# Routed experts in blocks of 256 slots, with all expert weights split once ahead of them

## The diff under test

Blocks of the routed stage have 256 slots instead of 512 (RT = 2 tiles of 128, RB = 256), and there are NRB = (8192 - 8) // 256 + 8 = 39 of them. All raw weights of the 8 experts are split once, in the shared-expert stage: behind each of its 32 tiles ScalarE makes the high half of one chunk (1,024 columns of w13 and 256 of w2) and VectorE the low half, in a ring of two chunk buffers that SP loads from the raw weights and stores, both halves, to two new tensors in HBM. A routed block loads the two halves of its expert from there, 16 KB a row in each of two w13 transfers and 8 KB a row of w2, into one of two buffers. The splits are gone from the routed stage. Its tiles are taken in pairs: a matmul of the first projection has 256 columns, one PSUM bank holds two tiles' outputs, and the operations of VectorE and ScalarE behind it cover both tiles. The back projection of a block runs inside the next block, and its results are taken one block later still. Rows in and results out have three buffers instead of two. The routed stage's loops are unrolled.

```diff
@@ -30,7 +30,11 @@
+RT = 2
+RB = RT * P
+NRB = (TOPK * B * S - E) // RB + E
+NFIT = (B * S + RB - 1) // RB
+CW = KT * 4 * P + D
...
@@ -1244,14 +1253,46 @@
+        chunk = ctx.enter_context(nc.sbuf_tensor("chunk", [P, 2, 2, CW], F32))
...
+                def load_chunk(k):
+                    e, j = k // NJ, k % NJ
+                    if k >= 2:
+                        sp.wait_ge(s_cst[k % 2], 32 * (k // 2))
+                    sp.dma_start(chunk[:, k % 2, 1, 0:W], a["w13"][k * P:(k + 1) * P, :]).then_inc(s_raw[k % 2], 16)
+                    sp.dma_start(chunk[:, k % 2, 1, W:CW], a["w2"][e * P:(e + 1) * P, j * D:(j + 1) * D]).then_inc(s_raw[k % 2], 16)
+                def store_chunk(k):
+                    e, j = k // NJ, k % NJ
+                    rows = slice(e * P, (e + 1) * P)
+                    sp.wait_ge(s_clo, k + 1)
+                    sp.dma_start(scratch["w13_split"][rows, 2 * W * j:2 * W * (j + 1)].rearrange("p (v c) -> p v c", v=2),
+                                 chunk[:, k % 2, :, 0:W]).then_inc(s_cst[k % 2], 16)
+                    sp.dma_start(scratch["w2_split"][rows, 2 * D * j:2 * D * (j + 1)].rearrange("p (v c) -> p v c", v=2),
+                                 chunk[:, k % 2, :, W:CW]).then_inc(s_cst[k % 2], 16)
+                def store_rows(i):
+                    sp.dma_start(scratch["h_acc"][i * BLK:(i + 1) * BLK, :].rearrange("(t p) d -> p t d", p=P), chip.h[:, BT * i:BT * (i + 1)]).then_inc(s_h0, 16)
+                load_chunk(0)
+                load_chunk(1)
+                for k in range(NC):
+                    store_chunk(k)
+                    if k + 2 < NC:
+                        load_chunk(k + 2)
+                    if k % NJ == NJ - 2 and k >= NJ:
+                        store_rows(k // NJ - 1)
+                    if k == 5 * NJ:
+                        sp.wait_ge(s_sent, 16 * TOPK * NT)
+                        sp.dma_start(route.token[:], scratch["slots"].rearrange("(n p) v -> p n v", p=P)).then_inc(s_tab, 16)
...
@@ -1278,13 +1319,16 @@
+                def tiles(i, first=False, second=False):
+                    for j in range(NJ):
+                        act_tile(act, u, s, i, j, bias, first, second)
+                        act.wait_ge(s_raw[j % 2], 32 * (NJ // 2 * i + j // 2 + 1))
+                        act.activation(chunk[:, j % 2, 0].bitcast(F32R), chunk[:, j % 2, 1], ACT.Copy).then_inc(s_chi, 1)
...
@@ -1302,6 +1346,8 @@
                         dve_tile(dve, u, s, i, j, bias, first)
+                        dve.wait_ge(s_chi, NJ * i + j + 1)
+                        dve.tensor_tensor(chunk[:, j % 2, 1].bitcast(F32R), chunk[:, j % 2, 1], chunk[:, j % 2, 0], ALU.subtract).then_inc(s_clo, 1)
...
+    RING = 3
+        w13 = [sb(f"w13_r{r}", [P, NJ, 2, KT, 4 * P]) for r in range(2)]
+        w2 = [sb(f"w2_r{r}", [P, NJ, 2, D]) for r in range(2)]
+        p_y = [ps(f"p_y_r{r}", [P, RT, D]) for r in range(2)]
+        s_w13 = [[sem(f"w13_loaded{r}_{t}") for t in range(NT2)] for r in range(2)]
+        s_w2 = [sem(f"w2_loaded{r}") for r in range(2)]
...
+                def load_w13(n, t):
+                    e = sp.value_load(route.expert[0:1, n:n + 1], min_val=0, max_val=E - 1)
+                    if n >= 2:
+                        sp.wait_ge(s_ph, 2 * NT2 * (n - 2) + 2 * t + 2)
+                    sp.dma_start(w13[n % 2][:, 2 * t:2 * t + 2].rearrange("p j v k c -> p (j v k c)"),
+                                 scratch["w13_split"][ds(e * P, P), 4 * W * t:4 * W * (t + 1)]).then_inc(s_w13[n % 2][t], 16)
+                def load_up_biases(n):
+                    e = sp.value_load(route.expert[0:1, n:n + 1], min_val=0, max_val=E - 1)
+                    if n >= 2:
+                        sp.wait_ge(s_st, 4 * NT2 * (n - 1))
+                    sp.dma_start(b13[:, n % 2], a["b13"][ds(e * P, P), :]).then_inc(s_b13[n % 2], 16)
+                def load_w2(n):
+                    e = sp.value_load(route.expert[0:1, n:n + 1], min_val=0, max_val=E - 1)
+                    if n >= 2:
+                        sp.wait_ge(s_dn[NT2 - 1], n - 1)
+                    sp.dma_start(w2[n % 2][:].rearrange("p j v d -> p (j v d)"), scratch["w2_split"][ds(e * P, P), :]).then_inc(s_w2[n % 2], 16)
+                    if n >= 2:
+                        sp.wait_ge(s_out, RT * (n - 1))
+                    sp.dma_start(b2[:, n % 2], a["b_out"][ds(e * P, P), :]).then_inc(s_b2[n % 2], 16)
+                for n in range(NRB):
+                    for t in range(NT2):
+                        load_w13(n, t)
+                    load_up_biases(n)
+                    if n:
+                        load_w2(n - 1)
+                load_w2(NRB - 1)
...
                 def gather(n):
+                    if n >= RING:
+                        pool.wait_ge(s_tr, n - RING + 1)
+                    for t in range(RT):
+                        pool.indirect_dma_start(x_in[:, n % RING, t], None, scratch["xn"],
+                                                bass.IndirectOffsetOnAxis(ap=route.token[:, RT * n + t, 0:1], axis=0)).then_inc(s_x[n % RING], 16)
                 def add_rows(n):
+                    pool.wait_ge(s_ys, RT * (n + 1))
                     if n:
+                        pool.wait_ge(s_y[(n - 1) % RING], 16 * RT * ((n - 1) // RING + 1))
+                    for t in range(RT):
+                        pool.indirect_dma_start(scratch["h_acc"], bass.IndirectOffsetOnAxis(ap=route.token[:, RT * n + t, 0:1], axis=0),
+                                                y_out[:, n % RING, t], None, compute_op=ALU.add).then_inc(s_y[n % RING], 16)
+                for n in range(RING):
+                    gather(n)
                 for n in range(NRB):
+                    if n + RING < NRB:
+                        gather(n + RING)
+                    if n:
+                        add_rows(n - 1)
+                add_rows(NRB - 1)
+                pool.wait_ge(s_y[(NRB - 1) % RING], 16 * RT * ((NRB - 1) // RING + 1))
...
+                def half(n, i, parity, t, hf, first):
+                    if not (first and t == 0):
+                        pe.wait_ge(s_st, 2 * (2 * NT2 * n + 2 * t + hf - 1))
+                    for c in range(2):
+                        for q, out in ((2 * hf, p1[hf]), (2 * hf + 1, p3[hf])):
+                            w = w13[parity][:, 2 * t + c].bitcast(F32R)
+                            mm = split_matmuls(pe, out[:, c], [(w[:, 0, k, q * P:(q + 1) * P], w[:, 1, k, q * P:(q + 1) * P]) for k in range(KT)],
+                                               [(x_hi[:, parity, k], x_lo[:, parity, k]) for k in range(KT)])
+                    mm.then_inc(s_ph, 1)
...
+                def body(n, first=False, last=False):
+                    i, parity = n // 2, n % 2
+                    pe.wait_ge(s_xl, n + 1)
+                    for t in range(NT2):
+                        pe.wait_ge(s_w13[parity][t], 16 * (i + 1))
+                        for hf in range(2):
+                            half(n, i, parity, t, hf, first)
+                        if not first:
+                            down(n - 1, (n - 1) // 2, 1 - parity, t, n <= 2)
+                        if t == 0 and not last:
+                            transposes(n + 1, (n + 1) % RING, (n + 1) // RING)
+                transposes(0, 0, 0, first=True)
+                for n in range(NRB):
+                    body(n, n == 0, n == NRB - 1)
...
+                def results(n):
+                    dve.wait_ge(s_dn[NT2 - 1], n + 1)
+                    dve.wait_ge(s_b2[n % 2], 16 * (n // 2 + 1))
+                    if n >= RING:
+                        dve.wait_ge(s_y[n % RING], 16 * RT * (n // RING))
+                    for r in range(RT):
+                        dve.tensor_tensor(y_out[:, n % RING, r], p_y[n % 2][:, r], b2[:, n % 2], ALU.add).then_inc(s_out, 1)
...
+                        if t == 0 and not last:
+                            rows(n + 1, 1 - parity)
+                        if t == 0 and n >= 2:
+                            results(n - 2)
...
@@ -2651,7 +2751,9 @@
-               "slots": nc.dram_tensor("slot_list", (NRB * BLK, 2), U32, kind="Internal").ap()}
+               "w13_split": nc.dram_tensor("w13_split", (E * P, NJ * 2 * KT * 4 * P), F32, kind="Internal").ap(),
+               "w2_split": nc.dram_tensor("w2_split", (E * P, NJ * 2 * D), F32, kind="Internal").ap(),
+               "slots": nc.dram_tensor("slot_list", (NRB * RB, 2), U32, kind="Internal").ap()}
```

More of the change, by code:

```diff
@@ L1255, in _ @@
+                store_rows(NB - 1)
+                for r in range(2):
+                    sp.wait_ge(s_cst[r], 32 * (NC // 2))
                 sp.wait_ge(s_tab, 16)
@@ L1350, in _ @@
             def _(sp):
[L1352 to L1372, removed]
@@ L1415, in transposes @@
+                def transposes(n, ring, turn, first=False):
+                    pe.wait_ge(s_x[ring], 16 * RT * (turn + 1))
                     if not first:
```

(50 more changed lines are left out.)

276 lines of the change are left out of this document (129 added, 147 removed).

## The computation

```python
def swiglu(x):
    g = jnp.minimum(x[..., ::2], LIMIT)
    l = jnp.clip(x[..., 1::2], -LIMIT, LIMIT)
    return g * jax.nn.sigmoid(ALPHA * g) * (l + 1.0)
...
def body(acc, p):
    ew1, eb1, ew3, eb3, ew2, eb2, ce = p
    h = swiglu((xt @ ew1 + eb1) * (xt @ ew3 + eb3))
    return (acc + ce[:, None] * (h @ ew2 + eb2), None)
routed, _ = jax.lax.scan(body, jnp.zeros_like(xt), (w1, b1, w3, b3, w2, b2, comb.T))
shared = swiglu((xt @ sw1 + sb1) * (xt @ sw3 + sb3)) @ sw2 + sb2
return (routed + shared).reshape(b, s, d)
```

## Where the time went without the edit

| what | value |
|---|---|
| median of three runs | 2261.88 us (2261.02 to 2266.56) |
| the profiled execution: its time, its span | 2262.76 us, 2260.9 us |
| shared-expert stage, second part | 533.5 to 769.6 us |
| routed stage, first weight load to the next stage's first load | 771.15 to 1505.52 us |
| PE, DVE, ACT, POOL busy over the span | 75%, 76%, 47%, 28% |
| DMA traffic over the span | 132.45 MB, mean 59 GB/s |

### One profiled run, no edit

The page is one execution under the profiler, slowest core; times in us unless marked ns, Lnnn a source line. Parts: engine busy times, 40 slices in busy tenths (PEclk is TensorE's granted clock), DMA queues, the critical chain, the costliest instruction groups (busy, mean ns, idle before and its releaser), DMA issues. The chain is left out here.

```text
span 2260.9 us, 29211 instructions
## 1 busy us (share of the span) xinstructions
PE 1705.2 (75%) x8484; PEld 1380.8 (61%) x8484; DVE 1728.1 (76%) x3152; ACT 1073.1 (47%) x1705; POOL 625.6 (28%) x455
## 2 busy tenths in 40 slices
PE   0046666435999699999999999927998489993876
PEld 0035555434888588888888888823454377883765
DVE  8948999654777578888888888846999477766787
ACT  0017665212333255555555555526887355542554
POOL 0204434104700213344433334320000133311553
PEclk9987776557999799999999999968999699996998
DMA  4320000111020334445544444340000100001001
GB/s 132 111 87 1 0 0 0 51 40 38 1 39 19 112 106 121 127 121 135 126 125 123 120 129 119 89 112 1 0 0 0 42 1 0 0 0 39 19 19 38
DMA packets 88122, 132.45 MB, mean 59 GB/s; under 512 B 26224, under 2 KB 67696, under 8 KB 86912
## 3 DMA queue, kind: packets, MB, share of 16 engines
q1 hardware_dynamic: 68352, 107.57, 15.4%
q0 software_dynamic: 19712, 24.20, 6.0%
HBM read 101.78 MB, written 30.04 MB: 58 GB/s over the span
## 5 line engine op out<-in xcount | busy, mean ns | idle before, releaser
L100 PE MATMUL p_r<-xs_hi,w_hi_r 128*128 128x512 f32 x736 | 295.5, 401 | 28.4 <-DVE g_r L1181 25.4
L102 PE MATMUL p_r<-xs_hi,w_lo_r 128*128 128x512 f32 x736 | 291.8, 396 | 0.0
L101 PE MATMUL p_r<-xs_lo,w_hi_r 128*128 128x512 f32 x736 | 291.3, 396 | 0.0
L1397 POOL DMA_INDIRECT h_acc<-y_out,slot_token x92 | 145.1, 1577 | 437.9 <-ACT y_out L1462 416.9
L100 PEld LDWEIGHTS p_r<-xs_hi,w_hi_r 128*128 128x128 f32 x736 | 139.4, 189 | 61.6 <-DVE g_r L1181 28.1
L1720 PE MATMUL p_j<-xa,wm_f 128*128 128x512 f32 (+1 forms) x384 | 169.8, 600 | 0.9 <-ACT gate L1804 0.9
L1389 POOL DMA_INDIRECT x_in<-token_rows,slot_token x92 | 113.2, 1230 | 180.3 <-POOLq L1204 150.1
L102 PEld LDWEIGHTS p_r<-xs_hi,w_lo_r 128*128 128x128 f32 x736 | 139.1, 189 | 32.4
L101 PEld LDWEIGHTS p_r<-xs_lo,w_hi_r 128*128 128x128 f32 x736 | 139.6, 190 | 28.7
L1157 ACT ACTIVATE lin_r<-p_r,b 128x512 f32<-128x512 f32 x184 | 124.5, 677 | 45.9 <-PE p_r L102 41.4
L1166 ACT ACTIVATE sg_r<-g_r 128x512 f32<-128x512 f32 x92 | 58.2, 633 | 182.9 <-DVE g_r L1183 182.9
(11 more groups left out here) (390 smaller groups left out, 5210.0 us busy)
## 6 DMA issues: line engine op xcount, KB each, us to landing
w_raw<-in_w SPq DMA_DIRECT2D x115, 512.0 KB, 3.6
h<-in_x SPq DMA_DIRECT2D x4, 1024.0 KB, 7.9
h_rows<-h SPq DMA_DIRECT2D x4, 1024.0 KB, 3.9
h<-h_rows SPq DMA_DIRECT2D x4, 1024.0 KB, 5.1
token_rows<-xn_rows SPq DMA_DIRECT2D x8, 512.0 KB, 3.0
h_acc<-h SPq DMA_DIRECT2D x8, 512.0 KB, 2.9
h<-h_acc SPq DMA_DIRECT2D x8, 512.0 KB, 8.7
out_h<-h SPq DMA_DIRECT2D x8, 512.0 KB, 2.9
```

The source lines that it names most:

```text
L100: pe.matmul(out, w_hi, m_hi, start=(first and k == 0), stop=False)
L101: pe.matmul(out, w_hi, m_lo, start=False, stop=False)
L102: mm = pe.matmul(out, w_lo, m_hi, start=False, stop=(last and k == n - 1))
L1397: pool.indirect_dma_start(scratch["h_acc"], bass.IndirectOffsetOnAxis(ap=route.token[:, BT * n + t, 0:1], axis=0), y_out[:, n % 2, t], Non ...
```

## Measured

The edit saved 2.3% of the run time.

| | kernel before | kernel after |
|---|---|---|
| median in the same comparison | 2262.81 us (2261.02 to 2266.56) | 2211.14 us (2207.87 to 2212.85) |
| ratio, 95% interval | | 0.9768 (0.9751 to 0.9785) |
| span of the profiled execution | 2260.9 us | 2206.1 us |
| up to the routed stage's first weight load | 771.15 us | 843.91 us (+72.8) |
| from there to the next stage's first load | 734.4 us | 606.7 us (-127.6) |

The measured time, 2211 us where 2194 was forecast, lies in the forecast's own range. The two terms behind it miss: the shared stage was to cost 8 us and cost about 73 (1.5 of these ahead of its first matmul), and the routed stage was to give 75.9 and gave 127.6. The misses, +65 and -52, nearly cancel.

A forecast was written before the change was run, and what follows sets the result against it. The prediction took PE to bound the kernel before and DMA the routed stage after. 2262.8 + 8 (shared stage) - 75.9 (routed stage) = 2194.9 us profiled, 2194 median; own range about 2163 to 2233, with rivals 2145 to 2300.

The forecast's parts named there:

- PE's pace: Rival, routed stage: loads faster than 456 GB/s hide DMA, PE sets the pace; stage 608 us, total 2143 us; chance 0.11.
- the chunk ring: Rival, shared-expert stage: chunk loads and stores wait for each other on SP, 9 us a chunk, total 2238 us; chance 0.12.
- PE after the change: Routed stage: PE's matmuls and transposes take 14.8 us a block of 256 slots, 577 us for 39 blocks.
- DMA after the change: Routed stage: weights at 400 GB/s take 13.1 us a block, engines are busy 16.4 us, so the bound moves to DMA.
- q0's: Routed stage: term for gathers and adds, 5.83 us for 512 slots, so 2.92 us of engine time a block.
- D: Routed stage: time a block keeps the sixteen DMA engines busy, weights plus biases plus gathers and adds; taken as 16.4 us.
- The start's wait for the first gather: Routed stage's start: 10 us in which PE waited before the change, taken as covered because weights load meanwhile.
- the 307 of the half-idle stage: Price of SP's transfers in the steady routed stage before, 307 GB/s, 17.1 us of weights a block; read as upper bound.
- The shared stage: Shared-expert stage: added chunk splits mostly hidden behind PE, +8 us, from bounds of 0 and +20.
- the ring's sum: Shared-expert stage: a chunk's load, store, issues and splits take 12.6 us of the two-buffer ring's 14.76, slack 2.2.
- The adds' chain: Rival, routed stage: each block's adds wait for the previous block's, 19.0 us a block, total 2295 us; 0.19 with low price.
- Nothing for the gate stage and the clock: Gate stage's larger table and longer code taken at nothing, bounds 0 and +3 us; PE's clock taken to stay at 1.00.

The follow-up runs named there:

- the run with two targets: Changed kernel with the adds of even blocks sent to a second HBM tensor, so an add waits for that of two blocks before; 2207.68 us, ratio 0.9758.

## Afterwards

### Why the prediction came out right, and where it was wrong

The time came out near by luck: two misses of opposite sign, and two of the rivals, PE's pace and the chunk ring, were each nearer to what happened in their stage than the forecast was.

**PE after the change: right.** 14.8 us a block were worked out from the pitches, and 14.67 measured. DVE off the path: right (326 of 460 us). Of the 127.6 us that the routed stage gave, about 93 are PE's smaller work (23 x 28.9 less 39 x 14.67) and about 32 the waits between PE's matmuls that went (1.5 us in each block before, 0.08 now). Which part of the change took these waits away no run shows, as its parts were not run one by one.

**DMA after the change: one term wrong, and with it the sentence that the bound moves clear of PE to DMA.** 400 GB/s was well chosen; the term that failed is q0's. I priced it by its share of the engines' time, 2.92 us a block, and added it to the weights. Measured, all traffic together runs at 400 GB/s, q0's 16.26 MB of 183.5 among it, so its 0.52 MB a block cost 1.3 us, and D is 13.1 + 0.39 + 1.3 = 14.8, not 16.4: hardly above PE's 14.67. The measured 14.75 is 1.65 less than 16.4, 64 us over 39 blocks, of which 52 show. The rest went at the ends: 606.7 - 39 x 14.75 = 31.5 us, where 18.9 were worked out. The start's wait for the first gather had been called covered, since weights load meanwhile. That would help a stage that goes at the weights' pace; here PE's work sets it as much, and PE stood idle until 8.9 us after SP's first load:

```profile
852.77 1.12 PE L1516 MATMUL p_t_r<-ident,x_in 128*128 128x128 f32 x4 [15.38 <-DMA x_in<-token_rows,slot_token]
```

So the stage went as the first rival, PE's pace, had it: 608 us were worked out for it, with that start, and 606.7 measured. Its condition, weights faster than 456 GB/s, was wrong for the same reason as the forecast; its remark that q0's share may be waiting, not work, was the point. Of the prices, the image load's 426 GB/s was nearer than the 307 of the half-idle stage.

The Trainium skill, "DMA: Bandwidth & Descriptors" (section "Specifications"), has a limit of about 358 GB/s from HBM for one core. 399 to 401 held for 460 us in three kernels here, on one core, so for this kernel it is no limit.

**The shared stage: wrong.** DVE's and ACT's operations cost what was worked out, 1.49 and 1.27 us, and PE's cover was there. What failed is the ring's sum, 12.6 us in 14.76 with 2.2 of slack. It let loads and stores of two chunks overlap, while SP's order lets one store be under way at a time: a store of 1 MB lands in 5.9 us behind the scatter, in the changed kernel as in the run with the scatter later, and the issues of a store and a load add 1.7, where 4.4 had been taken for the store from the earlier trace rows. It also took tiles as 7.38 us, the stage's length over 32, where they came every 6.96. The ring's rival named the order and priced it at 9 us a chunk; 8.10 were measured without the scatter. Neither had the scatter's 44 us: it stood in the kernel before as well, where little else used the engines (a share of 0.10 in the earlier trace rows). What did come as expected in kind is PE's wait for the results at a block's end, 0.5 to 1 us forecast and 15.9 / 6 = 2.6 measured. And the forecast's own range, 2163 to 2233, left the shared stage's bounds out, though it says that it has them: with 0 and +20 it would be 2155 to 2245.

**The adds' chain: its place was seen, its price not.** The adds land in 11.7 us, where 3.3 + 12 had been taken for them, GpSimd waits for nearly each, and yet the run with two targets shows it off the path. The Trainium skill, "DMA: Bandwidth & Descriptors" (section "Queues, rings and completion order"), has an engine finish a whole packet before it turns to another queue. Gathers do land later here, 9.8 us rather than 3.3; but with a sixth less traffic the adds landed no sooner, so the runs don't show that this rule is the cause.

**Nothing for the gate stage and the clock:** 1.5 us were lost ahead of the shared stage's first matmul, within the bounds. The clock stayed at 1.00 in the routed stage; in the shared stage's scatter part, in which PE waited up to 9.9 us at a time, its mean was 0.80, between the two levels, and the whole stage's 1,152 matmuls were busy 248.7 us instead of 228.9.

### What to carry to other kernels

A time that comes out right proves no mechanism: two terms of 65 and 52 us were wrong here, and only the stage boundaries show it. Price a shared DMA path by bytes over the rate that the whole path holds, not by adding the queues' shares of time. When one engine issues both loads and stores of a ring, write out its order and look for the wait that stands ahead of a finished piece of work: one more buffer did nothing until the wait was moved one store back.

### What the runs showed of the hardware that was not expected

All DMA traffic of the core held 399 to 401 GB/s, whether a block asked for 5.9, 6.4 or 7.0 MB. Sixty-four scatters of 0.07 MB in all made 1 MB stores beside them land in 11.3 us instead of 5.9, though their own packets took 3% of the engines' time.
